# Cross-attention and low-rank FFN in one kernel: the seam between the two halves rearranged

### What is the reference?

```python
def xattn(x, ctx):                       # x: layernormed
    q = heads(x @ Wq + bq); k = heads(ctx @ Wk + bk); v = heads(ctx @ Wv + bv)
    a = softmax(clip(q @ k.T * 32 ** -0.5, -1e4, 1e4))
    return merge(a @ v) @ Wo + bo

def ffn(x, U1, V1, b1, U2, V2, b2):      # x: layernormed; U1 512x128, V1 128x2048, U2 2048x128, V2 128x512
    return gelu_tanh((x @ U1) @ V1 + b1) @ U2 @ V2 + b2

x = x + xattn(layernorm(x), ctx_768)     # y in the kernel
x = x + ffn(layernorm(x))
```

### Which lines change?

The splits of V1 and U2 move from tiles 14 to 16 into tiles 4 to 12, in eight pieces of 512 columns, one a tile: ScalarE writes the high part, GpSimd the low part in the next tile. U1 and V2 stay whole. The order of the ring of four y buffers changes, so that blocks 0 and 1 lie in `fw`; their loads are issued in tile 12 and that of block 2 in tile 14, where before block 0 was loaded in tile 14, block 1 in the pass after tile 15 and block 2 after the last y was stored. VectorE takes the statistics of block 0 in tiles 13 and 14 and normalises it in tile 14; the turning of block 0 uses banks B4 and B7. The passes of the last tiles are written out for TensorE, ScalarE and VectorE. At the end of the kernel, the last products with U2 and V2 issue their matmuls that need only high parts before they wait for the low part, and the last block's additions of b2 come earlier.

```diff
-        y_ring = [xa, fw[:, 0:UB * D].rearrange("p (t d) -> p t d", t=UB),
-                  fw[:, FF:FF + UB * D].rearrange("p (t d) -> p t d", t=UB), xb]
+        y_ring = [fw[:, 0:UB * D].rearrange("p (t d) -> p t d", t=UB),
+                  fw[:, FF:FF + UB * D].rearrange("p (t d) -> p t d", t=UB), xa, xb]
...
-        z2_bank = lambda j, b, t: (B4[:, :], ps_s[:, 0, :])[t % 2] if is_block(0, j, b) else B6[:, :]
+        z2_bank = lambda j, b, t: (B4, B7, B4, B4)[t][:, :] if is_block(0, j, b) else B6[:, :]
+        o_bank = lambda j, b, u: B6 if is_block(NA - 1, j, b) and u else B7
...
+        NUV, UV0 = 8, 4
+        def uv_piece(i):
+            if i < 4:
+                cols = slice(i * NFF // 4, (i + 1) * NFF // 4)
+                return u2_r[:, 0, cols, :], u2_r[:, 1, cols, :], u2_f[:, cols, :]
+            cols = slice((i - 4) * FF // 4, (i - 3) * FF // 4)
+            return v1_r[:, 0, cols], v1_r[:, 1, cols], v1_f[:, cols]
...
         ADDS, STATS, NORMS = (1, 5, 9, 13), (5, 7, 9, 10), (12, 13, 14, 15)
+        LAST_ADDS = (1, 3, 5, 9)
...
# SP
+                    if is_block(UV0 + NUV, j, b):
+                        sp.wait_ge(uv_lo, NUV)
+                        for k in range(4):
+                            sp.wait_ge(y_out[k], 16 * (TB // TA))
+                        load_y(0, 0)
+                        load_y(0, 1)
                     if is_block(NA - 2, j, b):
-
                         for k in range(2):
-                            sp.wait_ge(y_out[k], 16 * (TB // TA))
+                            sp.wait_ge(y_out[k], 2 * 16 * (TB // TA))
                         sp.wait_ge(z_done, 2 * NA)
-                        load_y(0, 0)
-                    if is_block(NA, j, b):
-
-                        for k in range(2, 4):
-                            sp.wait_ge(y_out[k], 16 * (TB // TA))
-                        sp.wait_ge(ffn_lo[1], 1)
-                        load_y(0, 1)
+                        load_y(1, 0)
...
-                    if there(NB, j, b, 2):
+                    if there(NB, j, b, 2) and not is_block(0, j, b):
                         load_y(j + 1, b)
...
# GpSimd
+            def uv_low(i):
+                hi, lo, src = uv_piece(i)
+                pool.wait_ge(uv_hi, i + 1)
+                pool.tensor_tensor(lo, src, hi.bitcast(F32), ALU.subtract).then_inc(uv_lo, 1)
...
                     if there(NA, j, b, -1):
                         x_plus_bo(*shift(j, b, -1), 0)
-                        x_plus_bo(*shift(j, b, -1), 1)
+                        if not last:
+                            x_plus_bo(*shift(j, b, -1), 1)
+                    if 0 <= 2 * j + b - UV0 - 1 < NUV:
+                        uv_low(2 * j + b - UV0 - 1)
                     if there(NA, j, b, 0):
                         subtract_max(j, b, 1)
                         normalise(j, b, 0)
+                    if last:
+                        x_plus_bo(*shift(j, b, -1), 1)
...
# ScalarE, end of a tile's pass
+                    if 0 <= 2 * j + b - UV0 < NUV:
+                        uv_high(2 * j + b - UV0)
...
# VectorE, written out for tiles 14 and 15 (cut)
+                norm_stats2(0, 0, 2)
+                norm_stats2(0, 0, 3)
...
+                for t in range(UB):
+                    norm_z2(0, 0, t)
...
+                dve.wait_ge(u1_hi, 1)
+                dve.tensor_tensor(u1_r[:, 1, :, :], u1_f, u1_r[:, 0, :, :].bitcast(F32),
+                                  ALU.subtract).then_inc(u1_lo, 1)
...
# TensorE, from the scores of the last tile on (j = 7)
+                scores(j, 1, 0)
+                turn_z2(0, 0, 0)
+                turn_z2(0, 0, 1)
+                turn_probs(j, 0, 0, (0, 1))
+                project_out(j - 1, 1, 0)
+                turn_probs(j, 0, 0, (2,))
+                scores(j, 1, 1)
+                turn_probs(j, 0, 1, (0, 1))
+                turn_z2(0, 0, 2)
+                turn_probs(j, 0, 1, (2,))
+                project_out(j - 1, 1, 1)
+                turn_z2(0, 0, 3)
+                weigh_values(j, 0)
+
+                pe.wait_ge(u1_lo, 1)
+                project_u1(0, 0)
+                turn_probs(j, 1, 0, (0, 1))
+                project_out(j, 0, 0)
+                turn_probs(j, 1, 0, (2,))
+                pe.wait_ge(uv_lo, NUV)
+                pe.wait_ge(s_clip, 2 * NA)
+                hidden(0, 0, 0)
+                turn_probs(j, 1, 1, (0, 1))
+                hidden(0, 0, 1)
+                turn_probs(j, 1, 1, (2,))
+                project_out(j, 0, 1)
+                weigh_values(j, 1)
+                hidden(0, 0, 2)
+                hidden(0, 0, 3)
+
+                project_u2(0, 0, 0)
+                project_out(j, 1, 0)
+                project_out(j, 1, 1)
...
# TensorE, the last block's end
+                high(0)
+                high(1)
+                pe.wait_ge(q2_lo, NB)
+                low(0)
+                low(1)
+                for t in range(2, UB):
+                    high(t)
+                    low(t)
```

More of the change, by code:

```diff
@@ L188, in xattn_ffn @@
                              "xb_done", "y_done"))
-        ffn_hi = [sem(f"ffn_hi_{n}") for n in ("u1", "v1", "v2", "u2")]
-        ffn_lo = [sem(f"ffn_lo_{n}") for n in ("u1", "v1", "v2", "u2")]
+        u1_hi, u1_lo, v2_hi, v2_lo = (sem(n) for n in ("u1_hi", "u1_lo", "v2_hi", "v2_lo"))
+        uv_hi, uv_lo = sem("uv_hi"), sem("uv_lo")
         in_y = [sem(f"in_y{i}") for i in range(2)]
@@ L455, in body2 @@
                             rstd2_of(j + 1, b)
-                        if c in ADDS and there(NB, j, b, 0):
-                            y_plus_b2(j, b, ADDS.index(c))
+                        adds = LAST_ADDS if is_block(NB - 1, j, b) else ADDS
+                        if c in adds and there(NB, j, b, 0):
+                            y_plus_b2(j, b, adds.index(c))
             for j in range(NB // 2 + 1):
@@ L517, in heads_high, with uv_high @@
                                    bk_[:, :].rearrange("p (e t) -> p e t", e=2), ACT.Copy).then_inc(ot_hi, 1)
[L519 to L523, removed]
+            def uv_high(i):
+                hi, _, src = uv_piece(i)
+                act.wait_ge(in_ffn, 4 * 16)
+                act.activation(hi, src, ACT.Copy).then_inc(uv_hi, 1)
             def turned_z2(j, b, t):
@@ L551, in first_tiles @@
                 heads_high(0, 0)
[L553 to L601, removed]
             def gelu(j, b, c):
@@ L614, in gelu, with body @@
                                bias=b1_c[:, c:c + 1]).then_inc(h_gelu, 1)
+            def body(j):
+                if j == 0:
+                    first_tiles()
+                    return
+                if j == NA // 2 - 1:
+                    last_tiles()
+                if j >= NA // 2 - 1:
+                    return
+                for b in range(2):
+                    before, after = there(NA, j, b, -1), there(NA, j, b, 1)
+                    for u in range(2):
+                        if u == 0 and after:
+                            q_copy(*shift(j, b, 1), 0)
+                        if before:
+                            copy_probs(*shift(j, b, -1), u, (0, 1))
+                        if u == 1 and after:
+                            q_copy(*shift(j, b, 1), 1)
+                        if before:
+                            copy_probs(*shift(j, b, -1), u, (2,))
+                        if u == 0:
+                            exponent(j, b, 0)
+                    turned_z(j + 1, b)
+                    exponent(j, b, 1)
+                    if before:
+                        heads_high(*shift(j, b, -1))
+                    if 0 <= 2 * j + b - UV0 < NUV:
+                        uv_high(2 * j + b - UV0)
@@ new lines, in last_tiles @@
+            def last_tiles():
+                j = NA // 2 - 1
+                q_copy(j, 1, 0)
+                copy_probs(j - 1, 1, 0, (0, 1, 2))
+                exponent(j, 0, 0)
+                copy_probs(j - 1, 1, 1, (0, 1))
+                q_copy(j, 1, 1)
+                copy_probs(j - 1, 1, 1, (2,))
+                act.activation(u1_r[:, 0, :, :], u1_f, ACT.Copy).then_inc(u1_hi, 1)
+                act.activation(v2_r[:, 0, :], v2_f, ACT.Copy).then_inc(v2_hi, 1)
+                exponent(j, 0, 1)
+                heads_high(j - 1, 1)
+                turned_z2(0, 0, 0)
+                turned_z2(0, 0, 1)
+                copy_probs(j, 0, 0, (0, 1, 2))
+                exponent(j, 1, 0)
+                copy_probs(j, 0, 1, (0, 1))
+                turned_z2(0, 0, 2)
+                copy_probs(j, 0, 1, (2,))
+                turned_z2(0, 0, 3)
+                exponent(j, 1, 1)
+                heads_high(j, 0)
+                p1_high(0, 0)
+                copy_probs(j, 1, 0, (0, 1, 2))
+                gelu(0, 0, 0)
+                copy_probs(j, 1, 1, (0, 1))
+                gelu(0, 0, 1)
+                copy_probs(j, 1, 1, (2,))
+                act.wait_ge(xb_done, 2 * NA)
```

(158 more changed lines are left out.)

33 lines of the change are left out of this document (7 added, 26 removed).

### What does the profiler show before the change?

How to read it: one execution, slowest core, us unless ns; L and a number is a source line. 1 busy time by engine, 2 the same in 40 slices (tenths; PEclk the granted TensorE clock), 3 DMA queues, 4 the chain that set the end, 5 groups by cost and what they waited for, 6 DMA issues and landing times.

```text
span 581.2 us, 11992 instructions
## 1 busy us (share of the span) xinstructions
PE 557.4 (96%) x4804; PEld 464.9 (80%) x4804; DVE 486.9 (84%) x700; ACT 306.6 (53%) x505; POOL 366.7 (63%) x282
## 2 busy tenths in 40 slices
PE   8897999999999999999988997999999999999996
PEld 7686887889888988889876775888888888888884
DVE  5697889899888998899679987897979797978675
ACT  3444444454444444454455545766666666666662
POOL 2665957676767767776657555666565656565561
PEclk9997999999999999999989999999999999999999
DMA  8422072313231232202411423012121212101012
GB/s 320 149 77 75 20 290 93 101 36 103 92 110 59 70 112 92 99 37 67 143 59 54 131 62 135 1 56 90 55 91 56 90 55 90 56 19 55 18 57 88
DMA packets 25262, 50.35 MB, mean 87 GB/s; under 512 B 2936, under 2 KB 3064, under 8 KB 24824
## 3 DMA queue, kind: packets, MB, share of 16 engines
q1 hardware_dynamic: 24920, 49.07, 24.4%
q10 hardware_dynamic: 288, 0.52, 0.3%
HBM read 32.49 MB, written 16.78 MB: 85 GB/s over the span
## 4 chain that ended last, share of the span: by engine, by line
PE 79%; DVE 9%; DMA 4%; POOL 2%; ACT 2%; issue 2%; SPq 1%; POOLq 0%; DVEq 0%; ACTq 0%
PE bank L931 47%; PE ps_s L931 14%; PE bank L1005 5%; PE ps_s L979 5%; PE bank L1021 5%; PE bank L1046 2%; PE bank L953 2%; DMA ss<-in_wq 1%; DMA xs<-in_x 1%; DVE ss L712 1%; DVE ssum L726 1%; DVE z L665 1%; DVE smax L721 1%; DMA fw<-y_between 1%; POOL ss L381 1%
## 5 line engine op out<-in xcount | busy, mean ns | idle before, releaser
L451 POOL TENSOR_TENSOR hs_r<-ss,hs_r 128x512 fp32r<-128x512 f32 x63 | 90.8, 1441 | 89.4 <-ACT hs_r L634 88.9
L613 ACT ACTIVATE ss<-ps_s,once 128x512 f32<-128x512 f32 x128 | 88.1, 690 | 67.8 <-PE ps_s L931 64.4
L931 PE MATMUL ps_s<-p1t_r,v_r 128*128 128x512 f32 x384 | 112.2, 401 | 0.3 <-DVE p1t_r L777 0.3
L931 PE MATMUL bank<-hs_r,u_r 128*128 128x512 f32 x384 | 109.2, 393 | 0.7 <-DVE hs_r L788 0.7
L381 POOL TENSOR_TENSOR ss<-ss,smax 128x1232 f32<-128x1232 f32 x32 | 75.5, 2360 | 47.0 <-DVE smax L721 47.0
L931 PE MATMUL bank<-zt_r,wqo_r 128*128 128x256 f32 x768 | 98.9, 284 | 1.7 <-ACT qt L481 1.1
L931 PE MATMUL bank<-wqo_r,ot_r 128*128 128x512 f32 x384 | 99.1, 407 | 0.7 <-DVE ot_r L734 0.5
L931 PEld LDWEIGHTS bank<-zt_r,wqo_r 128*128 128x128 f32 x768 | 92.5, 188 | 3.8 <-issue 1.8
L931 PEld LDWEIGHTS bank<-hs_r,u_r 128*128 128x128 f32 x384 | 72.0, 188 | 17.9 <-DVE hs_r L788 1.2
L389 POOL TENSOR_TENSOR ss<-ss,rsum 128x1024 f32<-128x1024 f32 x32 | 61.6, 1924 | 37.0 <-DVE rsum L728 36.9
L931 PEld LDWEIGHTS bank<-wqo_r,ot_r 128*128 128x128 f32 x384 | 71.0, 191 | 16.7 <-DVE ot_r L734 0.9
(11 more groups left out here) (83 smaller groups left out, 820.9 us busy)
## 6 DMA issues: line engine op xcount, KB each, us to landing
xs<-in_x SPq DMA_DIRECT2D x64, 256.0 KB, 3.1
y_between<-xs SPq DMA_DIRECT2D x32, 256.0 KB, 2.0
xs<-y_between SPq DMA_DIRECT2D x4, 1024.0 KB, 5.8
fw<-y_between SPq DMA_DIRECT2D x4, 1024.0 KB, 5.5
out<-xs SPq DMA_DIRECT2D x16, 256.0 KB, 2.0
out<-fw SPq DMA_DIRECT2D x16, 256.0 KB, 2.0
ss<-in_wq SPq DMA_DIRECT2D x2, 512.0 KB, 7.7
xs<-in_Wo SPq DMA_DIRECT2D x1, 1024.0 KB, 11.2
```

Of the source, the lines that this page charges most:

```text
L451: pool.tensor_tensor(hs[:, c % 4, 1, :], hg[:, c % 4, :], hs[:, c % 4, 0, :].bitcast(F32), ALU.subtract)\
L613: act.activation(hg[:, c % 4, :], ps_s[:, c % 4, :], ACT.Gelu_apprx_tanh, bias=b1_c[:, c:c + 1]).then_inc(h_gelu, 1)
L931: mm = pe.matmul(ps, lhs(a), rhs(c), start=first and i == 0, stop=last and i == len(PASSES) - 1)
```

### How fast was the old version?

| what | value |
|---|---|
| median of 3 runs | 585.09 us (584.62 to 587.48) |
| the profiled execution, its own time | 583.29 us |
| its span in the profile | 581.2 us |
| PE busy | 557.4 us, 96% |
| PEld busy | 464.9 us, 80% |
| DVE busy | 486.9 us, 84% |
| ACT busy | 306.6 us, 53% |
| POOL busy | 366.7 us, 63% |
| DMA | 50.35 MB, mean 87 GB/s |

### Did it help?

Run time went down by 1.1%.

The changed kernel takes 578.23 us (median of 4 runs, 576.14 to 579.35) against 584.86 us; the ratio is 0.9893, 95% interval 0.9862 to 0.9923: 1.1% faster, 6.3 us by the ratio (the medians lie 6.6 us apart). The ratios in this document leave out two single executions far above all others of their kernel, one of 1103.6 us of the kernel before and one of 687.87 us of an experiment.

A forecast was written before the change was run, and what follows sets the result against it. The prediction took TensorE to bound the kernel in both halves. From 585.1 us it took 6 us at the seam, 1 us of clock and 1.5 us at the end, 8.5 us in all, and forecast 576.8 us, within 573.0 to 581.5.

The forecast's parts named there:

- 6 us at the seam: Seam: of 8.5 us in which TensorE has no matmul, all but a rest of 2.5 us is won back.
- 1 us of clock: Seam: a steadier TensorE gains another 1 us, where about 1.7 us were counted as lost to the clock.
- 1.5 us at the end: End, 5.4 us without a matmul: high parts first and earlier additions give about 1.5 us.
- this wait in its sum: Seam: TensorE stands 3.15 us because VectorE waited 4.14 us for block 2's y, which the change loads long before.
- The pieces cost nothing: Tiles 4 to 12: a 1.44 us subtraction on GpSimd fits, barely, into its idle gap of 1.47 us.
- the rival: Tiles 4 to 12: gap too small, eight tiles 1.4 us longer, 11.5 in all, 588 us; slower by over 0.5%: 0.05.
- The rest of 2.5 us at the seam: Seam: waits that stay, as VectorE now has block 0's normalisation beside tile 14's work, put at 2.5 us.
- 8.5 us without a matmul: Seam, 300 to 362 us: TensorE's time without a matmul, 1.4 + 7.1 us.
- The step that failed: Seam: VectorE is nearly full; taking the splits of V1 and U2 off it helps win back TensorE's idle time.
- the dip that the prediction read: Seam, 300 to 310 us: mean TensorE clock of 0.83, counted as about 1.7 us lost.

### Why was the prediction right, and where a step of it missed?

The prediction said 576.8 us (573.0 to 581.5), by 6 us at the seam, 1 us of clock and 1.5 us at the end; from 585.1 us these give 576.6. Measured were 578.23 us, ratio 0.9893 (0.9862 to 0.9923). The seam is the stretch from the scores of attention tile 14 to the product of FFN block 1 with U1, the end that from block 7's product with U1 on. In the pair of traces the seam gained 6.1 us (80.66 to 74.55) and the end 1.2 us.

**The main cause is the early load of block 2's y.** Before, it was issued after the last y of the attention half had been stored; VectorE waited 4.1 us for it in the middle of block 0, and TensorE 3.15 us for VectorE. With that load alone issued earlier, the old kernel's seam went from 80.66 to 77.59 us, and its ratio to the kernel before was 0.9920 (0.9890 to 0.9950). With the load alone put back, the changed kernel went from 0.9893 to 0.9947 (0.9913 to 0.9982) and showed a wait of 3.2 us again. It is half of the 6.1 us that the seam gained in the pair of traces. The prediction had this wait in its sum.

**The pieces cost nothing: right, with the sizes off.** The prediction put a subtraction of 512 columns at 1.44 us and the gap on GpSimd that takes it at 1.47 us, a mean over all of its gaps ahead of a subtraction of the maxima. In the traces a piece took 1.30 us, and the gap that it went into was one of 1.93 us, of which 0.66 us were left. The nine tiles from tile 5 to tile 14 took 168.10 us before and after, so the rival, 1.4 us more for each of eight tiles, fell.

**The rest of 2.5 us at the seam: missed.** The prediction counted 8.5 us without a matmul there and left 2.5, hence its 6 us. TensorE's time without a matmul fell from 9.0 to 5.3 us, by 3.7 us only. The other 2.4 us of the 6.1 are less busy time for the same matmuls, most of it because the clock was at full speed in this execution. That the seam's number came out at 6 is in part luck: with only the kernel's end put back, the same seam took 76.07 us in another execution, a gain of 4.6 us. The step that failed took the splits off VectorE as if the freed time became TensorE's. With only the pieces, that is the splits of V1 and U2 moved to tiles 4 to 12, TensorE's time without a matmul at the seam stayed at 9.1 us, and the ratio was 0.9972 (0.9944 to 1.0001); with pieces and early load it was 0.9927 (0.9910 to 0.9943).

What takes the place of the splits is in the trace. The changed kernel normalises block 0 ahead of the softmax of tile 15, the last tile. The four operations took 4.36 us there, beside GpSimd's multiplication, and in block 1 without GpSimd they take this (the changed kernel's timeline):

```profile
344.53 1.91 DVE L795 TENSOR_SCALAR once<-fw,mv_b,rstd_b 128x512 f32<-128x512 f32 x4
```

VectorE takes up tile 15's scores 5.2 us after TensorE began them, and 3.1 us in the kernel before. It is busy for 16.83 us of the 17.70 us of tile 15's pass (from its scores to the next product with U1). Moving ScalarE's exponential out of the way of the copy that TensorE waited for turned the 2.6 us wait into one of 1.8 us on VectorE; at the same clock that is worth some 0.8 us, an estimate, and by time (0.9864, 0.9825 to 0.9904) it can't be told from the changed kernel. That the slow normalisation is what makes tile 15 late was only read from the trace, not tried.

**1 us of clock: missed as a mechanism.** The prediction counted a clock of 0.83 over 10 us as 1.7 us lost. In the old kernel it cost almost nothing: the pass of tile 15 took 22.18 us at a clock of 0.92 and, with block 2's load issued early, 22.02 us at 1.00, with VectorE busy for 21.5 us of both. And the change does not cure it: its own seam ran in 74.55 us at full clock and in 76.07 us with a clock of 0.91 in tile 15. There the dip does cost 1.5 us, as TensorE works from its last wait to the end of the pass. So the dip that the prediction read should have stood at zero in its sum. Over whole executions a lower clock does go with a longer time (the kernel before: 582.54 us at a mean of 0.997, 587.38 us at 0.988); whether the change gained anything by the clock elsewhere isn't shown.

**The end, 1.5 us: right in kind, 1.24 to 1.32 us measured.** With the end put back alone, the last stretch took 42.95 against 41.63 us. 1.0 us of this is one subtraction of VectorE in the last chain, which took 1.67 us with an addition of b2 on GpSimd beside it and 0.69 us without. The other 0.3 us lies behind it, where the matmuls of the high parts now go first; the two edits were not tried apart.

Of the seam's other 3 us (77.59 to 74.55 us, both at full clock), the pieces, the new order and the earlier loads of blocks 0 and 1 share; how much is whose stays open, since by time the kernel with the old order, pieces and load (0.9927) and the changed one with its end put back (0.9904) have overlapping intervals.

### What carries over to other kernels?

Between two halves joined through DRAM, look first at when each load of the second half is issued and what it waits for: here a transfer held behind the last store was worth as much at the seam, 3.1 of 6.1 us, as all else that was rearranged there. Time freed on a helper engine is worth only what the next wait lets through, so name that wait before counting it. And charge a fallen TensorE clock only in stretches where TensorE itself sets the length: the same dip cost the old kernel nothing in tile 15's pass and the changed one 1.5 us.

### What did the runs show of the hardware?

- The clock falls after some waits and not after others. The level before the fall is 2.4 GHz (granted clock 1.00), that after it 1.2 GHz (0.51 right behind the wait). Behind a wait of 3.15 us at the turning of block 1, three matmuls of 512 columns took 0.94 us in the kernel before (row below), but 1.63 us with the load put back late, and 1.63 us behind 3.38 us with the pieces alone. Behind the same wait of 1.59 us in tile 15, twelve of them took 4.47 us in the kernel before and 3.06 us with the early load alone; behind one of 2.6 us they took 3.06 us in the changed kernel and 4.47 us with its end put back.

```profile
354.87 0.94 PE L931 MATMUL ps_s<-p1t_r,v_r 128*128 128x512 f32 x3
```

- VectorE can be slower when GpSimd works beside it: the same subtraction of 128x512 from two SBUF operands took 0.69 or 1.67 us, four tensor_scalar of 128x512 1.91 or 4.36 us. The Trainium skill, page "SBUF — State Buffer", section "SBUF: two separate sides", has the port pair that both engines use as "an exclusive lock, not a bandwidth split", taken by a VectorE operation in a 2-port mode or with two SBUF inputs. The subtraction agrees: it has two SBUF inputs, started 0.36 us after GpSimd's addition of 1.48 us, and ended 0.55 us after that did. The tensor_scalar has one SBUF input; that it ran in a 2-port mode isn't shown.
- The largest spread between runs lies at the start, not in the change: the stretch up to the scores of tile 5 took 110.6 to 116.9 us in seven profiles. One part of it is in tile 3, where SP issues 2.5 MB of FFN weights ahead of the next x tiles; VectorE waited for that x between 2.0 and 4.1 us, 2.0 before and 4.1 after in this pair. The row after the change:

```profile
88.72 0.69 DVE L691 BATCH_NORM_STATS2 stats<-xs 128x6 f32<-128x512 f32 x1 [4.06 <-DMA xs<-in_x]
```
